# Drains on GpSimd and four result buffers in the expert stage of a metaformer block

**Profiler page.** The page is one execution under the profiler, slowest core; times in us unless marked ns, Lnnn a source line. Parts: engine busy times, 40 slices in busy tenths (PEclk is TensorE's granted clock), DMA queues, the critical chain, the costliest instruction groups (busy, mean ns, idle before and its releaser), DMA issues.

```text
span 337.6 us, 8684 instructions
## 1 busy us (share of the span) xinstructions
PE 302.4 (90%) x3050; PEld 228.4 (68%) x3050; DVE 249.6 (74%) x596; ACT 179.6 (53%) x507; POOL 157.1 (47%) x162
## 2 busy tenths in 40 slices
PE   7999999999412898999999999999999999999960
PEld 7787534567311496888888888888888888877730
DVE  4898796779899699878888888888756464665430
ACT  4557484625816175676666767676444535354310
POOL 2315912456410822664745474757545363544331
PEclk9999999999855799999999999999999999999995
DMA  7500000011578384878687778674353433334310
GB/s 220 173 2 1 2 0 1 0 63 67 190 235 241 80 277 150 206 201 213 188 206 194 214 183 232 160 199 73 76 84 65 81 66 69 70 53 60 55 17 2
DMA packets 36361, 39.41 MB, mean 117 GB/s; under 512 B 8448, under 2 KB 32992, under 8 KB 36320
## 3 DMA queue, kind: packets, MB, share of 16 engines
q1 hardware_dynamic: 29344, 29.56, 29.5%
q0 software_dynamic: 6976, 9.31, 16.1%
HBM read 29.74 MB, written 9.11 MB: 115 GB/s over the span
## 4 chain that ended last, share of the span: by engine, by line
PE 73%; DVE 13%; DMA 8%; issue 2%; ACT 0%; POOLq 0%; SPq 0%; POOL 0%
PE ps L914 16%; PE ps L899 8%; PE ps L903 8%; PE ps L901 8%; PE ps L915 8%; DMA out<-fb,idx 7%; PE ps L758 6%; PE ps L739 4%; PE ps L853 2%; PE ps L767 2%; PE ps L771 2%; PE ps L774 2%; PE ps L847 2%; DMA cst<-const 2%; PE ps L711 1%
## 5 line engine op out<-in xcount | busy, mean ns | idle before, releaser
L676 ACT ACTIVATE fb<-ps,b1t 128x128 f32<-128x128 f32 (+7 forms) x312 | 81.7, 373 | 82.7 <-issue 81.0
L914 PE MATMUL ps<-wt,fb 128*128 x312 | 117.0, 379 | 0.0
L899 PE MATMUL ps<-fb,wt 128*128 128x128 f16 (+7 forms) x624 | 114.3, 214 | 2.6 <-DVE fb L1364 2.6
L903 PE MATMUL ps<-fb,wt 128*128 128x128 f16 (+7 forms) x624 | 114.3, 214 | 0.0
L901 PE MATMUL ps<-fb,wt 128*128 128x128 f16 (+7 forms) x624 | 114.2, 214 | 0.0
L532 POOL DMA_INDIRECT out<-fb,idx x39 | 64.3, 1649 | 93.7 <-DVE s2c L1407 54.8
L915 PE MATMUL ps<-wt,fb 128*128 x312 | 85.0, 272 | 0.0
L899 PEld LDWEIGHTS ps<-fb,wt 128*128 x624 | 61.0, 98 | 32.9 <-issue 3.1
L901 PEld LDWEIGHTS ps<-fb,wt 128*128 x624 | 60.4, 98 | 3.3
L522 POOL DMA_INDIRECT fb<-xn_rows,idx x39 | 50.3, 1291 | 25.3 <-DVE idx L1342 12.8
L903 PEld LDWEIGHTS ps<-fb,wt 128*128 x624 | 60.4, 98 | 0.0
(11 more groups left out here) (208 smaller groups left out, 390.4 us busy)
## 6 DMA issues: line engine op xcount, KB each, us to landing
wt<-w SPq DMA_DIRECT2D x32, 512.0 KB, 4.2
b2t<-b SPq DMA_DIRECT2D x39, 128.0 KB, 3.4
out<-xt SPq DMA_DIRECT2D x8, 256.0 KB, 2.1
xn_rows<-wt SPq DMA_DIRECT2D x8, 256.0 KB, 3.3
xt<-x_tok SPq DMA_DIRECT2D x4, 256.0 KB, 4.7
xt<-x_tok SPq DMA_DIRECT2D x2, 512.0 KB, 7.6
b1t<-params SPq DMA_DIRECT2D x39, 4.0 KB, 2.4
fb<-xn_rows,idx POOLq DMA_INDIRECT x39, 3.7
```

Of the source, the lines that this page charges most:

```text
L676: a = nc.scalar.activation(hid[:, s, f * P:f * P + ROWS[n]], h_ps(s)[:, f * P:f * P + ROWS[n]], ACT.Gelu_apprx_tanh, bias=b1t[:, n % NBIAS ...
L899: pe.matmul(dst, hi, xT[:, s, c * P:c * P + rows], start=(c == 0 and f % 4 == 0), stop=False, skip_group_check=True)
L903: m = pe.matmul(dst, lo, xT[:, s, c * P:c * P + rows], start=False, stop=(c == DC - 1), skip_group_check=True)
L914: pe.matmul(y_ps(s), hhi[:, s, f * P:(f + 1) * P], w, start=(f == 0), stop=False)
```

**Starting point.**

| what | value |
|---|---|
| median of 3 runs | 338.26 us (337.83 to 339.22) |
| the profiled execution | 339.53 us, its span 337.6 us |
| TensorE (PE) busy | 302.4 us, 90% of the span |
| VectorE (DVE) busy | 249.6 us, 74% |
| ScalarE (ACT) busy | 179.6 us, 53% |
| GpSimd (POOL) busy | 157.1 us, 47% |
| indirect adds (line 532), 39 of them | 64.3 us busy, 1649 ns each |
| indirect gathers (line 522), 39 of them | 50.3 us busy, 1291 ns each |
| GpSimd's wait before the adds, for VectorE's result | 54.8 us in all, 19 times |
| GpSimd's wait before the adds, for the landing of an add | 38.9 us in all, 20 times |

**Computes.**

```python
def _L0_ffn_ref(x, Wg, W1, b1, W2, b2):      # N = 2048 tokens, D = 256, E = 8, F = 1024
    xt = x.reshape(b * l, d)
    S = jax.nn.sigmoid(xt @ Wg)
    G, I = jax.lax.top_k(S, TOP_K)            # TOP_K = 2
    h = jax.nn.gelu(jnp.einsum('nd,edf->enf', xt, W1) + b1[:, None, :])
    y = jnp.einsum('enf,efd->end', h, W2) + b2[:, None, :]
    combine = jnp.zeros((N, E), dtype=x.dtype).at[jnp.arange(N)[:, None], I].add(G)
    out = jnp.einsum('ne,end->nd', combine, y)
    return out.reshape(b, l, d)
...
x = x + _L0_conv_ref(_ln_c(x), ...)
t = _to_tokens(x)
t = t + _L0_ffn_ref(_ln_t(t), L0_ffn_Wg, L0_ffn_W1, L0_ffn_b1, L0_ffn_W2, L0_ffn_b2)
x = _from_tokens(t, x)
```

**Change tried.** The result buffer `yb` has four places (`NYB`) instead of two and lies in the first four blocks of `xt`, whose contents have been written to `out` by then; `scaled` of tile n waits for the add of tile n - 4, and that of tile 0 for the writes of `xt`. GpSimd executes a drain before the adds of tiles 6, 12, 18, 24 and 30, after its wait for the landing of the add before and ahead of its wait for the tile's result. The adds are still issued one after the other's landing.

```diff
+NYB = 4
+RETIRE = range(6, TILES - 6, 6)
...
-        yb = view(5632, 2 * C).rearrange("p (s n) -> p s n", s=2)
+        yb = xt[:, 0:NYB, :]
...
                 if i > 0:
                     pool.wait_ge(add_out, 16 * i)
+                if i in RETIRE:
+                    pool.drain()
                 pool.wait_ge(y_done, i + 1)
                 nc.gpsimd.indirect_dma_start(
                     out=out, out_offset=bass.IndirectOffsetOnAxis(ap=idx[0:ROWS[i], i:i + 1].bitcast(U32), axis=0),
-                    in_=yb[0:ROWS[i], i % 2, :], in_offset=None, compute_op=ALU.add).then_inc(add_out, 16)
+                    in_=yb[0:ROWS[i], i % NYB, :], in_offset=None, compute_op=ALU.add).then_inc(add_out, 16)
...
-                if n >= 2:
-                    dve.wait_ge(add_out, 16 * n - 16)
+                if n == 0:
+                    dve.wait_ge(t_out, 16 * B)
+                if n >= NYB:
+                    dve.wait_ge(add_out, 16 * (n - NYB + 1))
                 q = slice(0, ROWS[n])
-                v.scalar_tensor_tensor(out=yb[q, s, :], in0=b2t[q, n % NBIAS, :], scalar=WS * HS, in1=y_ps(s)[q, C:2 * C],
+                v.scalar_tensor_tensor(out=yb[q, n % NYB, :], in0=b2t[q, n % NBIAS, :], scalar=WS * HS, in1=y_ps(s)[q, C:2 * C],
                                        op0=ALU.mult, op1=ALU.add).then_inc(ylo_done, 1)
                 dve.wait_ge(ylo_done, n + 1)
-                v.tensor_tensor_reduce(out=yb[q, s, :], in0=y_ps(s)[q, 0:C], in1=yb[q, s, :], scale=gates[q, n:n + 1],
+                v.tensor_tensor_reduce(out=yb[q, n % NYB, :], in0=y_ps(s)[q, 0:C], in1=yb[q, n % NYB, :], scale=gates[q, n:n + 1],
                                        scalar=0.0, op0=ALU.add, op1=ALU.add, accum_out=s2c[q, 0:1]).then_inc(y_done, 1)
```

**Effect.** Run time went down by 1.1%.

The changed kernel takes 334.81 us (median of 20 runs, 333.12 to 338.4) and the kernel before 338.6 us (median of 20, 337.83 to 339.61). The ratio is 0.9885, with a 95% interval of 0.9871 to 0.9900: 1.15% faster, 3.8 us by the medians. The profiled execution of after took 335.84 us, its span is 333.9 us; before they were 339.53 and 337.6. One of the 20 runs of the changed kernel, the one of 338.4, fell into a slower state and isn't in the ratio.

A forecast was written before the change was run, and what follows sets the result against it. The prediction took TensorE to bound the kernel where the change acts, and the adds to be the chain in the last tiles. Sum: 338.3 + 0.5 (fifth drain) - 2 (ending) = 336.8 us, range 333.8 to 340.0.

The forecast's parts named there:

- The mechanism: At the program's end: if GpSimd must clear 78 indirect transfers there, five drains do most of it earlier, under TensorE's work.
- I guess 2 us of the 5.4: Behind the last add's landing (332.2 to 337.6): the drains were to save 2 us of the program's 5.4 us ending.
- Four of the five drains: On GpSimd in mid-kernel: these drains fall where it idles one to three microseconds per tile; no cost was counted.
- The fifth drain: Before the add of 297.40, in the last tiles' chain of adds: costs 0.5 us, passed to the end nearly one for one.
- 0.0 us: Four result buffers: they remove VectorE's wait for the add two tiles back, which held nothing up; gain 0.0 us.
- The way to the other side: Rival: ending independent of transfers; fifth drain waits 2 us for the gather in flight, shifting the adds; 340.3 us; slower 0.17.

**Why the prediction had the mechanism and missed the size.**

The prediction said 336.8 us in a range of 333.8 to 340.0, and 47% for faster by over 0.5%. The time, 334.81 us, lies in the range; the gain is 3.8 us by the medians, where 1.5 us (338.3 to 336.8) was forecast.

**The mechanism was right.** The main cause of the gain is that the program ends sooner after its last add: from the start of that add to the end of the span it was 8.01 us, and it is 3.44 us. This stretch is a drain of GpSimd that every version of the kernel has at its end, and it is longer the more indirect transfers (gathers and adds) were issued since the last drain:

| kernel | transfers since the last drain | drain at the end | from the last add to the end | median |
|---|---|---|---|---|
| before | 78 | 7.99 us | 8.01 us | 338.6 us |
| four buffers, no drain | 78 | 7.99 us | 8.01 us | 338.91 us |
| four buffers, one early drain | 47 | 5.43 us | 5.39 us | 336.73 us |
| four buffers, one late drain | 11 | 3.48 us | 3.49 us | 337.74 us |
| four buffers, five drains (the change) | 11 | 3.41 us | 3.44 us | 334.81 us |
| two buffers, five drains | 11 | 3.55 us | 3.59 us | 336.12 us |
| four buffers, five drains ahead of the gathers | 12 | 3.51 us | 3.49 us | 338.17 us (on another chip, where the kernel before took 339.46) |

A drain in the middle of the program does part of this work earlier, where TensorE's work hides most of it.

**The failed step: "I guess 2 us of the 5.4".** That was the gain at the end of the program, and it measured 4.6 us. The term was a third of the stretch behind the last landing, taken without a reason, although the prediction's own condition, that GpSimd clears 78 transfers there, would leave little with 11. The trace of before could have sized it. The view of the chain that ended last has as its last piece one of GpSimd's sequencer (start, length within the chain, us):

```profile
329.36 1.53 POOLq L108
```

That is the drain of 7.985 us. From the end of the last add's issue (329.59 + 1.30) to the drain's end (337.34) are 6.45 us, or 0.083 us for each of 78.

**The price of each transfer.** The runs bear this number out. With 47 left, the same count gives 3.90 us (329.51 to 333.41), again 0.083 each. The one late drain, behind 67 transfers, took 5.54 us, 0.083 each. Drains that began with no gather in flight took 1.02 us for 12 and 1.54 us for 18, which is 0.085 and 0.086. With 11 left the clearing would take 0.9 us, but the last add lands later than that: the drain ended 0.48 to 0.53 us behind its landing in all four kernels with 11 or 12 left. So more or later drains could hardly shorten this ending further; no kernel with a number between 11 and 47 was run.

**Four of the five drains were taken to be free.** They were not. The prediction took the idle time of GpSimd per tile (one to three microseconds) for slack, and wrote that a late add costs TensorE nothing when there are more buffers. In the changed kernel the drains are 1.64 to 3.28 us long, because a gather is in flight when each begins: with the same five drains placed where none is, four took 1.02 us and one 1.54 us, and in the kernel with two buffers and five drains two ended 0.53 and 0.83 us behind the landing of the gather. The next add starts 0.76 us after a drain's end, so that 2.4 to 4.1 us pass from the landing of the add before, where 0.27 us is usual. From 167.55 to 196.16 us, between the first two drains, the adds followed each other after 5.0 to 6.1 us, about a tile's time, so the lag was not made up before the next drain; behind the third drain they were 4.1 to 4.8 us apart, and it shrank. The adds ran up to 12.65 us behind their results (tile 18; 1.42 us before), and the gathers stand in the same queue as the adds. They came late, TensorE waited for them, and the time from the first tile's result to the last one's was 196.13 us instead of 194.34: 1.8 us given back. With a single early or a single late drain nothing of this was lost (194.24 and 194.25 us).

**The fifth drain was to take 0.5 us and pass it on one for one.** Both halves were off, and the errors partly cancelled. It adds 2.15 us to the usual 0.27. But the adds from 292.22 on weren't a chain without slack. The prediction read the 0.8 us between the result and the add of 297.40 as a wait for the landing before; that landing was at 296.05, 1.35 us ahead of the add, and 0.8 us is what nearly every add of this kernel takes that waits for its result only. Those at 292.22 and 302.26 are of this kind too; the chain of landings begins with the add at 307.13. After the drain the next two adds followed after 4.30 and 3.94 us, where they had been 4.86 and 4.87 us apart, and at the end 0.72 us was left. With one late drain over 67 transfers in the same place, far longer than that slack, 3.6 of its 6 us did reach the end.

**The buffers.** "0.0 us" was right for them alone: with four buffers and no drain the ratio was 1.0000 (0.9985 to 1.0016). Beside the drains they keep VectorE from waiting for adds. With two buffers and the same drains those waits are 27.6 us, and TensorE loses 3.3 us instead of 1.8. In the median that wasn't separable (ratio 0.9903, 0.9874 to 0.9932, against 0.9885).

**The way to the other side** was a drain that waits for the gather in flight and takes 2 us, over an ending that stays. Its first half came true, its second didn't.

**What stays open.** The effects that the traces locate from the first expert result on make -4.57 + 1.79 + 0.72 = -2.1 us. That is near the forecast of -1.5 us only by luck: the gain was taken 2.6 us too small and the cost 2.0 us too small. The medians say -3.8 us, and the other 1.7 us are not explained. The profile of after has its first expert result 1.64 us earlier, before the changed lines run. All five profiles with drains have it at 130.8 to 131.1 us, the two without at 132.1 and 132.5. The profiled executions of the single drains were also 1.0 and 0.7 us faster than their kernels' medians, so for them this looks like the spread between executions, and the medians of these two fit about without it (traces without the early start 2.5 and 1.0 us, medians 2.0 and 1.0). The kernels with five drains fit better with it: the one with two buffers has 1.1 us by its trace and 2.6 by the medians, the one with the drains ahead of the gather 0.2 and 1.3. Nothing was run that tells whether drains change the beginning of an execution.

TensorE's loss may also be smaller in a typical execution than in the profiled one, which is 1.0 us above the median. The granted clock of each execution gives a hint. It has two levels, 1.00 and 0.50, and the low one holds for the ending (329.5 to 337.5 us before, 330.2 to 333.8 after), so the time at the low level can be estimated as 2 x (1 - mean clock) x span. For 19 executions of the changed kernel it is 24.5 us (standard error 0.5), for 15 of the kernel before from the later experiments 28.7 us (0.5). These 4.2 us are about what the shorter ending, less the later last add, accounts for (4.57 - 0.72 = 3.85). The time at the high level is 308.3 and 307.9 us (0.4 each), so only 0.5 us more, where a loss of 1.8 us would stand. That points to a smaller loss than the profile has; with these errors it doesn't show it.

**What to carry to other kernels.**

A GpSimd that issues many indirect DMAs leaves work for the end of the program. Compare the end of the span with the landing of the last transfer; if several microseconds are empty there, look among the sequencers' instructions for GpSimd's drain, and count 0.083 to 0.086 us for each transfer since the last one. Try drains while another engine is the bottleneck, and not one late and large in the stretch where GpSimd's adds are the path: there 3.6 of 4.5 us were given back. Count what each delays in the same queue, the gathers first. Moving the drains ahead of the gathers shortened them here and still lost time (ratio 0.9951 against 0.9885), since the gathers then waited for the adds. A single early drain took 2.6 us off the ending for no loss of TensorE; five took off 4.6 and lost 1.8 in the profiled execution.

**What was not expected of the hardware.**

A stretch in which no engine counts as busy can be one long instruction of a sequencer. Behind the last landing were 5.4 us, and 0.7 us when five drains had run; both are the rest of GpSimd's drain at the end, 7.99 and 3.41 us long. The drain at the beginning of the same program, with no transfer before it, took 0.17 us. The Trainium skill says in "Perfetto Trace Analysis", section "DMA Instruction — SWDGE (GPSIMD)", that the end which the profiler reports for such an instruction is the end of making its descriptors and not of moving the data. The trace agrees: the last add of the kernel before is shown for 1.30 us and landed after 2.6 us. What a drain still does for a transfer that has landed isn't to be seen, only what it takes: with 78 of them 6.45 us from the end of the last issue on.

The second surprise is in the beginning. Sixteen identical products of TensorE with constants, which stand ahead of the expert stage and whose results nothing uses, came after a stretch at a granted clock of 0.50 (95 to 109 us, the level of 1.2 GHz), in which TensorE was busy for 1.5 and 1.9 us. They took 6.00 us in the profile of before and 5.04 us in that of after, because the clock rose to the level of 2.4 GHz at another moment of them; over 109 to 120 us it was granted 0.76 and 0.88 on average. Chain that ended last, kernel before:

```profile
108.49 0.71 PE ps L839 x16
109.20 6.00 PE ps L847 x16
```

The same of the kernel after:

```profile
107.81 0.71 PE ps L843 x16
108.52 5.04 PE ps L851 x16
```

The 0.68 us at their start had come with the input: the first large constants landed after 5.7 us and after 5.0 us. Together that is the 1.64 us by which the two profiles differ before the expert stage, more than some of the effects that this change is made of.
